# Fused FFN-attention-FFN layer on 8 cores: another order of loads, statistics and normalizations in the opening stage, and of two weight loads before attention

## The diff under test

In the opening stage GpSimd issues w1's first half only after tile 1 has landed, and its second half after the second pair of tiles has its scale and bias; SyncE holds tiles 4 and later until the first half has landed. A third buffer is added for the normalized tiles ("rooms"), so that a block's buffer is reused by the third block after it. Tables now say which statistics and which normalizations belong to each step: VectorE does the statistics behind its first-layer evictions, ScalarE the normalizations behind its own eviction in the step, one to three steps after the statistics. The last step is 26 and not 29, and the last normalizations are inside the steps. Later, GpSimd issues the loads of Q's and of K's weights directly behind the couplings of the block, ahead of that iteration's stores and not behind those of tiles 1 to 3.

```diff
--- before.py
+++ after.py
@@ -60,19 +60,26 @@
 
 
 
+
 P_TURNED = 4
-P_STEPS = range(4, 30)
-P_AHEAD = 2
-P_T = {9: 1, 13: 2, 21: 3}
+P_ROOMS = 3
+P_STEPS = range(4, 27)
+P_STATS = {4: (4,), 5: (5,), 6: (6,), 7: (7,), 8: (8,), 9: (9,), 10: (10, 11), 11: (12,),
+           12: (13, 14), 13: (15,), 14: (16,), 15: (17,), 16: (18, 19, 20), 17: (21,), 18: (22,),
+           19: (23,), 20: (24,), 21: (25, 26), 22: (27,), 23: (28, 29, 30), 24: (31,)}
+P_NORM = {7: (4, 5), 9: (6, 7), 11: (8, 9), 12: (10, 11), 14: (12,), 15: (13, 14), 16: (15,),
+          17: (16, 17), 18: (18, 19), 19: (20,), 20: (21,), 21: (22,), 22: (23, 24),
+          23: (25, 26, 27), 24: (28, 29), 25: (30, 31)}
+P_T = {10: 1, 13: 2, 21: 3}
 P_UV = {**{4 + i: (0, i) for i in range(8)}, **{12 + i: (1, i) for i in range(4)},
-        **{13 + i: (1, i) for i in range(4, 8)}, 22: (2, 0), 24: (2, 1), 26: (2, 2), 28: (2, 3)}
-P_XS = {10: 1, 15: 2}
+        **{13 + i: (1, i) for i in range(4, 8)}, 22: (2, 0), 24: (2, 1), 25: (2, 2), 26: (2, 3)}
+P_XS = {11: 1, 15: 2}
 P_L2 = {16: 0, 23: 1}
-P_L3 = {18: 0, 25: 1}
-P_L4 = {19: 0, 26: 1}
+P_L3 = {18: 0, 24: 1}
+P_L4 = {19: 0, 25: 1}
 P_GELU1 = {12: (0, 0), 13: (0, 1), 14: (0, 2), 15: (0, 3), 17: (1, 0), 18: (1, 1), 19: (1, 2),
            21: (1, 3)}
-P_SUMS = {22: 4, 25: 5, 29: 6}
+P_SUMS = {22: 4, 24: 5, 25: 6}
 P_LAST = 12
 QK_ORDER = ["qk"] + ["kq"] * (NB - 1)
 
@@ -241,7 +248,7 @@
     xt, _ = sb("xt", [128, 2, DT, T], BF16)
     xr, xro = sb("xr", [128, 4, D], F32)
     xtok, _ = sb("xtok", [128, NTT, D], BF16)
-    xtok_b, _ = sb("xtok_b", [128, NTT, D], BF16, xro)
+    xtok_b, _ = sb("xtok_b", [128, 2, NTT, D], BF16, xro)
 
     r0 = top[0]
     top[0] += 40960
@@ -388,7 +395,9 @@
 
     def xtok_tile(ph, b, tt):
 
-        return (xtok_b if ph == "P" and b % 2 == 1 else xtok)[:, tt, :]
+        if ph == "P" and b % P_ROOMS:
+            return xtok_b[:, b % P_ROOMS - 1, tt, :]
+        return xtok[:, tt, :]
 
     def sums_of(ph, b):
 
@@ -813,10 +822,11 @@
                 s.wait_ge(*(xn3_st[tt].at(b - 1) if b > 0 else xn2_st[tt].at(NB - 1)))
                 if b > 0 and tt == 0:
                     s.wait_ge(*full_at(("M", "B", b - 1)))
-            elif b >= 2:
-                s.wait_ge(*full_at(("M", "P", b - 2)))
-                if b >= P_TURNED + 2:
-                    s.wait_ge(*xn1_st[i % 8].at(i - 8))
+            elif b >= P_ROOMS:
+                s.wait_ge(*full_at(("M", "P", b - P_ROOMS)))
+                if b >= P_TURNED + P_ROOMS:
+                    j = i - 4 * P_ROOMS
+                    s.wait_ge(*xn1_st[j % 8].at(j))
             if ph == "P":
                 s.wait_ge(*x0_ld[i % 8].at(i))
                 s.wait_ge(*stat_ok.at(i // 2))
@@ -1065,8 +1075,6 @@
             normalize("P", 0, tt)
         transposed(0)
         for i in P_STEPS:
-            if i > 4:
-                normalize("P", (i - 1) // 4, (i - 1) % 4)
             if i in P_L3:
                 gelu3("A", P_L3[i], 0)
             if i in P_L4:
@@ -1074,14 +1082,14 @@
                 tanh4("A", P_L4[i], 0)
             if i in P_UV:
                 k_group("A", P_UV[i][0], 3 * P_UV[i][1])
+            for j in P_NORM.get(i, ()):
+                normalize("P", j // 4, j % 4)
             if i in P_T:
                 transposed(P_T[i])
             if i in P_GELU1:
                 gelu1("A", P_GELU1[i][0], 0, P_GELU1[i][1])
             if i in P_L2:
                 gelu2("A", P_L2[i], 0)
-        for tt in range(1, NTT):
-            normalize("P", NB - 1, tt)
         k_group("A", 2, P_LAST)
         gnet("A", 1)
         gnet("A", 2)
@@ -1615,25 +1623,23 @@
             statistics("P", 0, tt)
         transposed(0)
         feature_sums("A", 0)
-        statistics("P", 1, 0)
         prepare_w1(0)
-        statistics("P", 1, 1)
         token_sums("P", 0)
         for i in P_STEPS:
-            statistics("P", (i + P_AHEAD) // 4, (i + P_AHEAD) % 4)
-            if i == 6:
+            if i == 7:
                 prepare_w1(1)
+            if i - 1 in P_SUMS:
+                token_sums("P", P_SUMS[i - 1])
             if i in P_XS:
                 feature_sums("A", P_XS[i])
             if i in P_UV:
                 uv_group("A", P_UV[i][0], 3 * P_UV[i][1] + 1)
                 uv_group("A", P_UV[i][0], 3 * P_UV[i][1] + 2)
+            for j in P_STATS.get(i, ()):
+                statistics("P", j // 4, j % 4)
             if i in P_T:
                 transposed(P_T[i])
                 token_sums("P", P_T[i])
-            if i - 1 in P_SUMS:
-                token_sums("P", P_SUMS[i - 1])
-        token_sums("P", NB - 2)
         token_sums("P", NB - 1)
         mean_of_tokens("A")
         uv_group("A", 2, P_LAST + 1)
@@ -1841,10 +1847,12 @@
         step(g.memset(half[:, 0:1], -0.5))
         g.memset(tmp[:, :, :], 0.0).then_inc(*iota_ok.up("iota"))
         g.wait_ge(*iota_ok.at("iota"))
-        for h in range(2):
-            load(w1[:, h], cw1[:, h], DT, 4, w1_ld[h], "w1")
+        g.wait_ge(*x0_ld[1].at(1))
+        load(w1[:, 0], cw1[:, 0], DT, 4, w1_ld[0], "w1")
         for j in range(2 * NB):
             pair_statistics(j)
+            if j == 1:
+                load(w1[:, 1], cw1[:, 1], DT, 4, w1_ld[1], "w1")
             if j % 2 == 1:
                 block_statistics(j // 2)
             if j == 4:
@@ -1858,6 +1866,12 @@
         load(wo_st, woT, DT, 4, wv_ld, "ld")
         for b in range(1, NB + 1):
             couplings("A", b - 1)
+            if b == FOLD_M + 1:
+                g.wait_ge(*freed_at(("F", "m", 14)))
+                g.wait_ge(*freed_at(("F", "m", 15)))
+                load(wq_sb, wqT, DT, 4, wqk_ld[0], "ld")
+            if b == FOLD_M + 2:
+                load(wk_sb, wkT, DT, 4, wqk_ld[1], "ld")
             if b == 2:
                 g.wait_ge(*freed_at(("G", "A", 2)))
                 load(wv_st, wv, DT, 4, wv_ld, "ld")
@@ -1870,12 +1884,6 @@
                 g.wait_ge(*freed_at(("F", "v", 14)))
                 g.wait_ge(*freed_at(("F", "v", 15)))
                 load(mem_st, memT, DT, 4, mem_ld, "ld")
-            if b == FOLD_M + 1:
-                g.wait_ge(*freed_at(("F", "m", 14)))
-                g.wait_ge(*freed_at(("F", "m", 15)))
-                load(wq_sb, wqT, DT, 4, wqk_ld[0], "ld")
-            if b == FOLD_M + 2:
-                load(wk_sb, wkT, DT, 4, wqk_ld[1], "ld")
             if b < NB:
                 store_tile("A", b - 1, 0)
                 store_tile("A", b - 1, 1)
@@ -1994,6 +2002,8 @@
         for i in range(SEQ // 128):
             if i >= 8:
                 q.wait_ge(*xn_ok.at(("P", (i - 8) // 4, i % 4)))
+            if i == 4:
+                q.wait_ge(*w1_ld[0].at("w1"))
             q.dma_start(out=x0_ring[:, i % 8, :],
                         in_=hs[i * 128:(i + 1) * 128, :]).then_inc(*x0_ld[i % 8].up(i, 16))
             if i - 8 >= 4 * P_TURNED:
```

## The computation

```python
x = x + 0.5 * ffn(layernorm(x))          # called A in the kernel
x = x + attn(layernorm(x))               # B
x = x + 0.5 * ffn(layernorm(x))          # C

def ffn(x):
    gf = global_net(x.mean(axis=1))      # needs every token of the sequence
    out = x
    for _ in range(3):
        h = gelu(out @ w1 + b1); h = gelu(h @ w2 + b2); h = gelu(h @ w3 + b3)
        tf = sigmoid(h @ w4 + b4)
        coupling = 0.1 + adaptive_range * (0.7 * gf + 0.3 * tf - 0.5) * 2.0
        o_r, o_i, p_r, p_i = split(out, 4)
        out = out + coupling * concat([p_r, -p_i, -o_r, o_i])
    return out

def attn(x):
    q, k, v = x @ w_q.T, x @ w_k.T, x @ w_v.T
    sq, sk = elu(q) + 1, elu(k) + 1      # memory branch: sq @ memory / (sq @ memory_norm)
    # local branch, chunk by chunk: causal (sq sk^T) v, normalized, with a carried state
    return (g * memory_output + (1 - g) * local_output) @ w_o.T
```

## The kernel as it stood

| what | us |
|---|---|
| median of three runs | 1717.06 (1705.27 to 1722.69) |
| the profiled execution's own time | 1700.71 |
| span of its slowest core (core 3) | 1699.2 |
| spans of the other cores | 1671.1 to 1690.3 |
| TensorE busy | 1591.9 (94%) |
| VectorE busy, of 20 us, in 40:60 and in 60:80 | 19.02 and 19.02 |
| VectorE busy, of 30 us, in 100:130 | 16.21 |
| first tile's statistics start | 6.85 |
| first first-layer group (L477) starts | 30.04 |
| last first-layer group before the last token sums starts | 116.91 |
| Q's weights issued; issue to landing | 466.16; 27.0 to 31.7 |
| K's weights issued; issue to landing | 522.61; 32.3 to 41.3 |
| Q's matmuls of block 0 (L571) start; K's start | 540.58; 564.66 |
| scores (L595) start | 591.57 |
| tile stores (L1821) issued in 455:460, issue to landing | 4.7 to 5.3 |
| tile stores issued in 465:482, behind Q's weights | 21.1 to 32.5 |
| tile stores issued in 509:520 | 3.5 to 7.1 |

### One profiled run, no edit

One profiled execution on the slowest core, in us unless ns is written; L12 is line 12 of the kernel. 1 busy time (PEld: TensorE's weight loads), 2 busy tenths in 40 slices (PEclk: granted clock), 3 DMA queues, 4 the chain that ended last, 5 costly groups with the idle time before them and its releaser, 6 DMA issues.

```text
span 1699.2 us, 27859 instructions; the slowest of 8 cores (1671.1 to 1699.2 us)
## 1 busy us (share of the span) xinstructions
PE 1591.9 (94%) x8356; PEld 743.6 (44%) x8356; DVE 1017.9 (60%) x1798; ACT 896.7 (53%) x1359; POOL 329.9 (19%) x866
## 2 busy tenths in 40 slices
PE   3988999999989599999999999999999999999994
PEld 2543444444434244444444444444444444444453
DVE  5967676556563473636365454536455576776677
ACT  2775788875777415041322314150415677777775
POOL 2540243330332120110102020101110001111123
PEclk9999999999989899999999999999999999999997
DMA  8686168254299982341514233222332114344224
GB/s 210 170 223 131 44 146 171 90 136 111 84 147 112 238 220 69 79 120 40 160 26 149 51 124 75 87 87 76 105 100 75 26 51 125 102 122 113 87 76 173
DMA packets 162016, 192.40 MB, mean 113 GB/s; under 512 B 116944, under 2 KB 124112, under 8 KB 160592
## 3 DMA queue, kind: packets, MB, share of 16 engines
q1 hardware_dynamic: 140768, 111.18, 27.2%
q0 software_dynamic: 21104, 79.44, 17.0%
HBM read 100.16 MB, written 78.64 MB: 105 GB/s over the span
## 4 chain that ended last, share of the span: by engine, by line
PE 76%; DVE 8%; DMA 6%; ACT 5%; issue 4%; POOL 1%; DVEq 0%; SPq 0%; ACTq 0%; POOLq 0%
PE ps L489 15%; PE ps L477 12%; PE ps L571 11%; PE ps L623 6%; PE ps L560 6%; PE ps L636 6%; PE ps L651 6%; PE ps L499 4%; PE ps L546 3%; DMA x_d<-xr 2%; DMA xt<-xn_d 2%; PE ps L595 2%; PE ps L640 2%; PE ps L508 1%; DMA x_ring<-hs 1%
## 5 line engine op out<-in xcount | busy, mean ns | idle before, releaser
L832 ACT ACTIVATE xtok<-xr,st_nmr,st_r 128x1024 bf16<-128x1024 f32 x32 | 39.7, 1241 | 309.9 <-POOL st_nmr L1724 297.6
L489 PE MATMUL ps<-h_a,w 128*128 128x512 bf16 x768 | 171.4, 379 | 10.7 <-ACT h_a L884 10.2
L489 PE MATMUL ps<-h_c,w 128*128 128x512 bf16 x672 | 150.5, 379 | 4.8 <-ACT h_c L884 4.7
L1048 ACT ACTIVATE ebuf<-ps 128x512 bf16<-128x512 f32 x128 | 75.8, 595 | 142.6 <-PE ps L571 139.6
L477 PE MATMUL ps<-xt,w 128*128 128x512 bf16 x512 | 133.1, 383 | 2.1 <-DVE w L1225 2.1
L1680 POOL TENSOR_SCALAR tmp<-mv 128x1 f32<-128x1 f32 (+2 forms) x56 | 13.1, 234 | 597.2 <-DVE mv L1167 595.7
L623 PE MATMUL ps<-wmo,sq 128*128 128x512 bf16 x512 | 121.9, 384 | 1.2 <-DVE xr L1572 1.2
L571 PE MATMUL ps<-xt,wk_sb 128*128 128x512 bf16 x512 | 113.5, 383 | 10.1 <-DMA wk_sb<-wkT 10.1
L560 PE MATMUL ps<-wvo,xt 128*128 128x512 bf16 x512 | 115.1, 386 | 4.9 <-DMA xt<-xn_d 4.9
L489 PEld LDWEIGHTS ps<-h_a,w 128*128 128x128 bf16 x768 | 73.7, 98 | 105.1 <-issue 19.1
L571 PE MATMUL ps<-xt,wq_sb 128*128 128x512 bf16 x512 | 111.8, 379 | 0.0
(11 more groups left out here) (255 smaller groups left out, 3027.1 us busy)
## 6 DMA issues: line engine op xcount, KB each, us to landing
x_d<-xr POOLq DMA_DIRECT2D x64, 512.0 KB, 3.7
xr<-x_d SPq DMA_DIRECT2D x60, 512.0 KB, 3.6
x_ring<-hs SPq DMA_DIRECT2D x32, 512.0 KB, 10.5
xr<-hs SPq DMA_DIRECT2D x32, 512.0 KB, 5.2
xn_d<-xtok POOLq DMA_DIRECT2D x64, 256.0 KB, 3.7
out<-xr POOLq DMA_DIRECT2D x24, 512.0 KB, 3.2
sk_d<-sk SPq DMA_DIRECT2D x7, 1024.0 KB, 4.5
out<-xr SPq DMA_DIRECT2D x8, 512.0 KB, 2.7
```

The lines of the kernel that those rows point to most:

```text
L489: i = te.matmul(out=ps[:, bks[et], :], lhsT=w2[:, kt, et * 128:(et + 1) * 128], rhs=ffn[ph]["h1"][:, kt, :], start=(kt == 0), stop=(kt == ...
L1048: s.activation(out=ebuf[:, n % 2, :], in_=ps[:, bk, :], func=AF.Exp).then_inc(*e_ok.up(n))
```

## Expected

TensorE was taken to bound the kernel nearly everywhere, so only its waits could be won: 8 us in the opening stage plus 9 us at attention's start, 17 us of 1717, giving 1700 us, range 1684 to 1717.

## On the chip

New time over old: 0.9746, so faster.

The changed kernel takes 1670.99 us, the median of four runs (1670.27 to 1673.13), against 1715.99 us for four runs of the kernel before (1705.27 to 1722.69): ratio 0.9746, interval 0.9694 to 0.9797. It gained 45 us where 17 were forecast.

What follows compares the result with a forecast made beforehand.

Steps and rivals of the forecast that it cites:

- only its waits in two places can be won: Whole kernel: TensorE bounds it nearly everywhere, so only its waits in the opening stage and at attention's start can shrink.
- The opening stage gives 8 us: Opening stage: 3 us from earlier first tiles and 5 us from the last normalizations, together 8 us.
- 3 kept of the earlier first tiles: Opening stage, first transposes' 17.6 us wait: tile 3 lands some 5 us sooner, of which 3 us is kept.
- 5 of the last normalizations: End of the opening stage: of TensorE's 7.5 us wait, three rooms and statistics spread over earlier steps give back 5 us.
- The 8.3% of the chain: Opening stage, 40 to 80 us: VectorE's statistics as share of the chain, a reason not all of 5 us lasts.
- The start of attention gives 9 us: Attention's start: 10 us of waits and 2 us for the clock, less 3 us for late stores, net 9 us.
- 10 of 17.9 us of waits: Attention's start: TensorE's waits for K's weights (10.1 us) and the evicted K (7.8 us) give back 10 us.
- 2 for the clock: Attention's start: 2 us won back for the clock, which was 0.59 in 560:570.
- 3 for late stores: Attention's start: stores behind the weights land after 21.1 to 32.5 us against about 5, holding tile loads; 3 us charged.
- The second of the two waits, for the evicted K: Attention's start: TensorE's 7.8 us wait only shrinks, because the tile loads also wait for stores.
- The sum starts from 1717 us: Whole kernel: the 17 us of gains were taken from 1717 us, giving 1700 us.
- K's weights are the wait to remove (10.1 us): Attention's start: issued some 13 us earlier, K's weights should be there when Q's matmuls end; the wait was 10.1 us.

## Looking back

### Why the prediction was wrong

The main cause: in the kernel before, the load of Q's weights and a transposing load of xt started at the same moment, at about 466 us, and on some cores both were stretched: in the trace the transposing load took 33 to 41 us on four cores and 26 to 27 on the others. TensorE then waited for it, tile loads and the second transposing load came behind it late, and the kernel ends with its slowest core; 28 of 33 runs of the kernel before ended above 1690 us. With the transposing loads held back until the weights had landed, and nothing issued earlier, the kernel took 1679.06 us against a median of 1708.14 for the kernel before beside it; with the early issue of the weights alone it took 1678.19 us, and with the full change, beside other runs of the kernel before (1715.99), 1670.99 us. So the late cores that are gone are worth 30 us by the runs taken side by side, and 37 by the 1716 us that the full change is compared with; how late the slowest core is varies between groups of runs, and the 7 us between the two aren't settled. The opening stage is worth 6 to 8 us: 7.2 by the two medians (1678.19 to 1670.99, not taken side by side), 5.8 by the middle core span with the opening stage alone, 8.4 on the cores that were on time before.

Point by point:

- *TensorE bounds the kernel, and only its waits in two places can be won.* Right. TensorE's busy time hardly moved, 1591.9 to 1585.9 us.
- *The opening stage gives 8 us: 3 kept of the earlier first tiles, 5 of the last normalizations.* Right as a sum, within its spread of 6 to 8. The parts differ: the transposes' wait shrank by 6.3 us and the wait for the last normalizations by all of its 7.5, and new waits of 2.8, 2.4 and 1.3 us took back a part. (The 8.3% of the chain that it put down to the statistics in 40 to 80 us is their share of the first 150 us.)
- *The start of attention gives 9 us: 10 of 17.9 us of waits, 2 for the clock, less 3 for late stores.* This is the step that failed: it measured 30 to 37 us. That a weight load and a transposing load share the DMA engines was seen for K's weights alone; for Q's weights it was overlooked, although the table of the profile before had their 27.0 to 31.7 us to landing. So the wait for xt (4.9 us on the slowest core of the trace) was put at nothing. The second of the two waits, for the evicted K, was thought to stay for the most part and fell from 7.8 to 1.6 us, since the transposing load ahead of the tile loads fell from 41.44 us to 9.25 us on the same core. That core reached the scores, attention's first step behind Q and K, at 591.6 us before, where a core on time did at 565.5 and the same core after the change at 556.0. The 26 us can be added up: 22.8 us of waits (4.9, 10.1 and 7.8) against 1.8 on the core on time, and an estimate of 5 us for the clock, which was 1.00 in 480:490, fell to 0.50 in 500:510, just behind the first wait, and to 0.59 in 560:570, behind the others (about half of the 5.6 and of the 5.3 us of busy TensorE there). The prediction took 12 of them, and paid 3.
- *The sum starts from 1717 us.* The profiled execution had taken 1700.71 us, 16 us less than the median, and its cores spread over 28 us. Both numbers said that the slowest core loses a varying amount, and that the median execution loses more than the one in the trace. Subtracting waits of the trace from the median kept these 16 us in the forecast. From the cores on time a nearer sum could be read: 1672 us of span, less 8 for the opening stage, is 1664, and the changed kernel's slowest core came to 1669.8.
- *Stores behind the weights land late and hold tile loads back, 3 us.* They did land late: 17.9 to 19.2 us for two tile stores of the changed kernel against about 5 before, and SyncE's next three tile loads took 36.76 us to issue (21.47 to 21.91 before on cores 5 and 0). No wait of TensorE shows it. It even helped: the transposing load behind those tile loads started at 477.91 us and not at 466, when the weights, issued at 454.60 us, had already landed. That the early issue separates the two is in part this side effect.
- *K's weights are the wait to remove (10.1 us).* The largest wait at attention's start was not the largest cause. With K's weights alone moved, six of ten runs still had a core above 1690 us (median 1703.7); with Q's alone moved, none of three (median 1681.49), although K's weights still ran beside a transposing load of 23 to 26 us on every core. A late first load delays all that follows it in SyncE's queue. That K's overlap never makes a core late by itself isn't shown by three runs. With both overlaps in, cores 3 and 4 before had the longer of their two stretched loads beside K's weights, and so had a core of the run with the opening stage alone (30.11 and 36.47 us), which waited 1.6 us for xt and 6.2 us for K's weights.

What stays open is why the stretch hits some cores and not others. On a core on time the pair took 26 us, about what the two take one after the other (17.5 to 20.6 us and 5.0 to 8.5 us where the transposing load was held back), so there the engines are merely shared; on a late one it took 33 to 45 us, and the DMA engines counted as busy while they moved half as much (98 against 187 GB/s in the 34 us from 466 to 500). Which property of the transfers does that, the other cores' reads of the same weights for example, wasn't tried.

The Trainium skill, "DMA: Bandwidth & Descriptors", section "Issuing engines are not separate DMA queues", says that DMAs started by the scalar, sync or gpsimd engine run on the same 16 DMA engines and interleave. The traces agree with it on the cores on time: 26 us for the pair, where apart they take 17.5 to 20.6 and 5.0 to 8.5 us. The 41 and 45 us of the late cores go beyond what that section states.

### What to carry to other kernels

On several cores, look at the spans of all of them before sizing a change: if most agree and a few are late, the slowest core's waits are a sample of a varying loss, and what a repair can give is at most the distance from the timed median to the cores on time (here 1716 less 1673, 43 us, of which 30 to 37 came), not a part of one trace's waits. Where the profiled execution is quicker than the median, part of the loss isn't in the trace at all. A large load on one queue and a transposing load on another are worth keeping apart in time, even by making the second wait; compare how long the same load takes on each core.

### What the runs showed of the hardware

A transposing load of one block of xt (512 by 1024 bf16), read for the first two blocks of attention, took 5.0 to 15.2 us of issuing when nothing large ran beside it, 18 to 27.5 us beside a weight load (4 MB read, 2 MB written) on most cores, and 28.6 to 45 us on some cores of the same execution. The weight load took 13 to 17 us to land when it ran ahead of the stores and apart, 17.5 to 20.6 us behind the stores and apart, and up to 41.3 us in the worst pairs. A 512 KB store issued behind it landed after 17.8 to 32.5 us, and after 3.5 to 7.1 us where no weight load ran ahead of it. Which cores were late changed from run to run, and by how much the kernel before was held varied between groups of runs: 8 of 13 runs above 1690 us in one, 16 of 16 in another.
